# The first batch of a decoder layer in another order: score products among weight transposes, batch 2's quantising later

### Which function is being tuned?

```python
def act_quant(x):
    scale = jnp.max(jnp.abs(x)) / FP8_MAX        # over the whole tensor, all batches
    return (x / scale).astype(jnp.float8_e4m3fn), scale
qkv = jnp.einsum('bsh,hf->bsf', x, W_qkv)        # q, k, v: (4, 16 heads, 256, 16)
q8, q_scale = act_quant(q); k8, k_scale = act_quant(k); v8, v_scale = act_quant(v)
scores = jnp.einsum('bhqd,bhkd->bhqk', q8, k8) * (q_scale * k_scale) / sqrt(hd)
out = jnp.einsum('bhqk,bhkd->bhqd', softmax(scores), v8) * v_scale
x = _layernorm(x + out @ W_out + b_out)
...
sim = jnp.einsum('bhnd,bhmd->bnm', Q, K) / (sqrt(d) * H)   # from ctx_512, Wq, Wk
A = jax.nn.sigmoid(sim) * (sim >= top_k(sim, 76)[0][:, :, -1:])
x = _layernorm(x + (1 - gamma) * x + gamma * (A + A.T) / 2)
...
scores = x @ gate_w.T; ew, ei = top_k(scores, 2); ew = softmax(ew)
routed = sum over experts e of comb[t, e] * ((silu(x @ w_gate[e].T) * (x @ w_up[e].T)) @ w_down[e].T)
x = _layernorm(x + routed + sigmoid(x @ se_gate_w.T) * shared(x))
```

### What was edited?

The order of the work on each engine is changed up to batch 0's experts; what is computed stays. The maximum of the last block of keys is taken from its bank, not from the copy in SBUF, and ScalarE scales queries and keys after the first of two scale signals. Context similarities, weight transposes and score products alternate in another order on TensorE, and some of them take other banks; query scores run through the two token halves of a head pair before the next pair; the keys' semaphore covers a pair of heads instead of half of them. Batch 2's queries and keys get their rounders after batch 0's second norm, its queries are quantised and moved ahead of its keys. Rounds of batch 1's top-k are taken ahead of batch 0's experts.

```diff
-        plan(("sim", 2), "ST0")
-        plan(("sim", 3), "ST0")
         early = [("xt", 0), ("xt", 1), ("qk", 0), ("qk", 1), ("xt", 2), ("xt", 3)]
-        early += [("qk", n) for n in range(2, 8)] + [("v", n) for n in range(4)] + [("wt", n) for n in range(NWG)]
+        early += [("qk", n) for n in range(2, 8)] + [("v", n) for n in range(4)]
+        early += [("wt", n) for n in (0, 1, 2, 3, 8, 9)] + [("sim", 2), ("sim", 3)] + [("wt", n) for n in (4, 5, 7, 6)]
...
                 for hh in range(HG):
                     sp.dma_start(kmask[HD * hh:HD * (hh + 1), b % 2, hh:NH:HG, :],
-                                 k8[HD * hh:HD * (hh + 1), :, :]).then_inc(km_done[hh // 4], 16)
+                                 k8[HD * hh:HD * (hh + 1), :, :]).then_inc(km_done[hh // 2], 16)
...
             for b in range(B + 1):
-                if b + 2 < B:
+                if b == 0:
+                    move_queries(2)
+                    move_keys(2)
+                elif b + 2 < B:
...
             on_grid(1, 1)
+            pool.wait_ge(rounders_done[0], 2)
+            on_grid(0, 2)
             on_grid(1, 0)
-            on_grid(0, 2)
...
-                    on_grid(2, 1)
...
                     on_grid(2, 0)
+                    on_grid(2, 1)
...
-                act.wait_ge(scales_done, 2 if kind < 2 else 3)
+                act.wait_ge(scales_done, 1 if kind < 2 else 3)
...
             for n in range(2, 8):
+                if n == 7:
+                    act.wait_ge(last_peak, 1)
...
                     tanh_sim(0)
-            values_out(0)
...
             scale_qkv(0, 0)
-            for n in range(1, 4):
-                values_out(n)
+            values_out(0)
+            context_q(1)
+            weigh_sim(0)
+            values_out(1)
             scale_qkv(1, 1)
-            context_q(1)
+            values_out(2)
+            values_out(3)
+            weights_out(0)
+            scale_qkv(1, 0)
+            weights_out(1)
+            weights_out(2)
+            scale_qkv(0, 2)
+            weights_out(3)
+            weights_out(8)
+            weights_out(9)
+            maxima_out(0, 0)
+            exponentials(0, 0, 2)
+            weights_out(4)
+            exponentials(0, 2, 3)
             similarities(2)
-            scale_qkv(1, 0)
+            exponentials(0, 3, 4)
             similarities(3)
-            weigh_sim(0)
-            for n in range(6):
-                weights_out(n)
-            scale_qkv(0, 2)
-            for n in range(6, NWG):
-                weights_out(n)
-            maxima_out(0, 0)
-            exponentials(0, 0, 6)
+            exponentials(0, 4, 5)
+            weights_out(5)
+            weights_out(7)
+            exponentials(0, 5, 6)
+            weights_out(6)
...
             weights_out(NWG + 1)
+            scale_qkv(1, 2)
...
             attended(0, 0)
-            exponentials(0, 12, 14)
-            weights_out(NWG + 3)
-            exponentials(0, 14, NH)
+            exponentials(0, 12, NH)
+            maxima_out(1, 0)
             weights_out(NWG + 4)
-            gates_out()
-            scale_qkv(1, 2)
             attended(0, 1)
-            maxima_out(1, 0)
...
                 nxt, second = b + 1 < B, b + 2 < B
-                if second:
-                    scale_qkv(b + 2, 1)
-                    scale_qkv(b + 2, 0)
...
                     attention_across(0)
+                    weights_out(NWG + 3)
                     exponentials(1, 2, 4)
+                    scale_qkv(2, 1)
+                    scale_qkv(2, 0)
                     maxima_out(1, 1)
+                    gates_out()
...
                 hf, kind, g = n // 4, (n // 2) % 2, n % 2
+                if n == 7:
+                    src = full(dve, ("qk", n))
+                    dve.tensor_reduce(amax[:, kind, 2 * hf + g:2 * hf + g + 1], src[:, :], AX.X, ALU.max,
+                                      apply_absolute_value=True).then_inc(last_peak, 1)
+                    break
...
             after(m)
+            dve.wait_ge(last_peak, 1)
...
             dve.tensor_scalar(gdiag[:, :], ident[0:2, 0:2], gmax[:, 0:1], None, ALU.mult).then_inc(gmax_done, 1)
-            m = abs_max(2, 0, ("v", 0), vraw[:, 0:2, :].rearrange("p t c -> p (t c)"))
...
             quantize_first()
+            m = abs_max(2, 0, ("v", 0), vraw[:, 0:2, :].rearrange("p t c -> p (t c)"))
             m = abs_max(2, 1, ("v", 1), vraw[:, 2:4, :].rearrange("p t c -> p (t c)"))
+            topk_rounds(0, 6, 7)
             m = abs_max(2, 2, ("v", 2), vraw[:, 4:6, :].rearrange("p t c -> p (t c)"))
+            row_maxima(0, 0, 1)
...
             dve.tensor_reduce(amax3[:, 2:3], amax[:, 2, :], AX.X, ALU.max).then_inc(amax_done, 1)
+            row_maxima(0, 1, 2)
             src = full(dve, ("mx", 2))
             release(dve.tensor_reduce(gmaxv[:, :], src[0:1, 0:P], AX.X, ALU.max), ("mx", 2))
-            rounders(1, 1)
+            row_maxima(0, 2, 3)
...
             dve.reciprocal(inv3[:, 2:3], scale3[:, 2:3]).then_inc(scales_done, 1)
-            topk_rounds(0, 6, 7)
-            row_maxima(0, 0, 1)
+            rounders(1, 1)
+            row_maxima(0, 3, 8)
+            split_maxima(0, 0)
+            rounders(0, 2)
             rounders(1, 0)
-            row_maxima(0, 1, 9)
-            split_maxima(0, 0)
-            row_maxima(0, 9, 12)
-            rounders(0, 2)
-            row_maxima(0, 12, NSF)
+            row_maxima(0, 8, NSF)
             split_maxima(0, 1)
+            topk_rounds(0, 7, 8)
             row_maxima(1, 0, 2)
-            topk_rounds(0, 7, 8)
-            row_maxima(1, 2, 5)
             topk_rounds(0, 8, 9)
-            row_maxima(1, 5, 9)
+            row_maxima(1, 2, 4)
+            topk_rounds(0, 9, ROUNDS)
+            row_maxima(1, 4, 8)
             split_maxima(1, 0)
-            row_maxima(1, 9, 11)
-            topk_rounds(0, 9, ROUNDS)
             adjacency(0)
             rounders(1, 2)
-            row_maxima(1, 11, 13)
+            row_maxima(1, 8, 12)
...
                     heads_out(0)
-                    row_maxima(1, 13, NSF)
+                    row_maxima(1, 12, NSF)
                     split_maxima(1, 1)
-                    rounders_of_queries_and_keys(2)
...
                     norm2(0)
+                    rounders_of_queries_and_keys(2)
...
                     topk_rounds(1, 0, 2)
-                    topk_rounds(1, 2, cuts[2])
+                    topk_rounds(1, 2, 5)
...
                 if first == 0:
-                    if b < 2:
-                        pe.wait_ge(quantized[0], 2 * (b + 1))
-                    else:
+                    if b >= 2:
...
                 for i in range(first, last):
-                    g, t, hp = i // (2 * HG // 2), (i // (HG // 2)) % 2, i % (HG // 2)
+                    g, t, hp = i // (2 * HG // 2), i % 2, i // 2 % (HG // 2)
                     u = hp // 2
-                    if g == 0 and t == 0 and hp % 2 == 0:
-                        pe.wait_ge(km_done[u], 16 * 4 * (b + 1))
+                    if g == 0 and t == 0:
+                        pe.wait_ge(km_done[hp], 16 * 2 * (b + 1))
+                        if b < 2 and hp % 2 == 0:
+                            pe.wait_ge(quantized[0], 2 * b + u + 1)
...
-            values(0)
+            similarities(1)
             great_transpose(0, amax3[:, 0:2])
-            similarities(1)
...
             end_fill(pe.matmul(dst[:, 0:2], ones[0:2, :], gdiag[:, :], start=True, stop=True), ("mx", 1))
+            values(0)
+            context_q(1)
             for n in range(1, 4):
                 values(n)
-            context_q(1)
+            query_scores(0, 0, 2)
+            weights_across(0)
+            weights_across(1)
             great_transpose(2, amax3[:, 2:3])
-            similarities(2)
+            query_scores(0, 2, 3)
+            weights_across(2)
...
             end_fill(pe.matmul(dst[:, 0:1], ones[0:1, :], gmaxv[:, :], start=True, stop=True), ("mx", 3))
+            query_scores(0, 3, 4)
+            weights_across(3)
+            query_scores(0, 4, 5)
+            weights_across(8)
+            query_scores(0, 5, 7)
+            weights_across(9)
+            query_scores(0, 7, 10)
+            maxima_across(0, 0)
+            key_scores(0, 0)
+            key_scores(0, 1)
+            query_scores(0, 10, 12)
+            weights_across(4)
+            key_scores(0, 2)
+            query_scores(0, 12, 14)
+            similarities(2)
+            key_scores(0, 3)
+            query_scores(0, 14, NSF)
             similarities(3)
-            query_scores(0, 0, 2)
-            for n in range(NWG - 2):
-                weights_across(n)
-                query_scores(0, n + 2, n + 3)
-            weights_across(NWG - 2)
-            weights_across(NWG - 1)
-            query_scores(0, NWG, NWG + 1)
-            maxima_across(0, 0)
-            query_scores(0, NWG + 1, NWG + 2)
-            for n in range(NWG):
```

(75 more changed lines are left out.)

### What did one profiled run look like?

One profiled execution on the slowest core, in us unless ns is written; L12 is line 12 of the kernel. 1 busy time (PEld: TensorE's weight loads), 2 busy tenths in 40 slices (PEclk: granted clock), 3 DMA queues, 4 the chain that ended last, 5 costly groups with the idle time before them and its releaser, 6 DMA issues.

```text
span 235.3 us, 4072 instructions
## 1 busy us (share of the span) xinstructions
PE 216.1 (92%) x1380; PEld 157.7 (67%) x1380; DVE 183.9 (78%) x568; ACT 119.0 (51%) x211; POOL 94.6 (40%) x99
## 2 busy tenths in 40 slices
PE   7999997879989899799899999998998999999991
PEld 2554765736555568567656777875566999889980
DVE  6299689999989869999999889988965878562123
ACT  2444465789896871118965644667734411224100
POOL 8400037649045540432441526268292245122621
PEclk9999999999999999999999999999999999999999
DMA  4799100000000016000001060000000600006001
GB/s 136 248 356 307 62 8 14 24 0 3 0 3 5 19 29 202 0 0 3 1 24 28 0 221 29 0 1 0 3 0 20 207 22 1 3 24 223 4 0 45
DMA packets 12207, 13.39 MB, mean 57 GB/s; under 512 B 2445, under 2 KB 11418, under 8 KB 11674
## 3 DMA queue, kind: packets, MB, share of 16 engines
q1 hardware_dynamic: 12186, 13.13, 18.0%
HBM read 11.18 MB, written 1.09 MB: 52 GB/s over the span
## 4 chain that ended last, share of the span: by engine, by line
PE 45%; DVE 5%; ACT 4%; issue 3%; POOLq 0%; POOL 0%; ACTq 0%; DVEq 0%
PE MU L1319 11%; PE MG L1319 9%; PE MU L1332 4%; PE MG L1332 4%; PE AV L1276 3%; PE SA L1332 3%; PE ST L1261 3%; ACT wgu_expo_silu L636 2%; PE AV L1301 2%; PE SA L1242 2%; PE AV L1158 2%; DVE negm L898 2%; PE SA L1158 1%; PE AV L1352 1%; DVE work L823 1%
## 5 line engine op out<-in xcount | busy, mean ns | idle before, releaser
L470 POOL TENSOR_TENSOR wd_hid<-hid,cb 128x512 f32<-128x512 f32 x20 | 25.7, 1301 | 46.4 <-DMA cb<-comb_dram 25.2
L636 ACT ACTIVATE wgu_expo_silu<-ST,cexp 128x512 f32<-128x512 f32 x64 | 40.3, 687 | 8.0 <-PE ST L1261 8.0
L898 DVE TENSOR_REDUCE negm<-SA 128x2 f32<-128x512 f32 x64 | 41.0, 682 | 1.6 <-PE SA L1242 1.2
L664 ACT ACTIVATE wgu_expo_silu<-MG 128x512 f32<-128x512 f32 x20 | 12.0, 598 | 45.4 <-PE MG L1319 45.4
L417 POOL TENSOR_TENSOR qs<-qs,qm 128x512 f32<-128x512 f32 x11 | 14.0, 1272 | 48.7 <-DVE qm L869 39.5
L976 DVE TENSOR_TENSOR hid<-MU,wgu_expo_silu 128x512 f32<-128x512 f32 x20 | 13.8, 690 | 17.6 <-PE MU L1319 15.3
L1261 PE MATMUL ST<-qx,kmask 128*128 128x256 bf16 x128 | 23.0, 274 | 4.7 <-ACT wgu_expo_silu L636 2.8
L818 DVE MAX8 top<-work 128x8 f32<-128x256 f32 x72 | 26.7, 413 | 0.0
L823 DVE MATCH_REPLACE8 work<-top,work 128x256 f32<-128x256 f32 x64 | 25.7, 408 | 0.0
L447 POOL TENSOR_TENSOR rstd<-vare,halfneg 128x2 f32<-128x2 f32 (+1 forms) x16 | 10.2, 639 | 37.6 <-DVE vare L923 37.5
L1242 PE MATMUL SA<-kmask,qx 128*128 128x512 bf16 x64 | 21.9, 381 | 3.4 <-DVE negm L898 3.4
(11 more groups left out here) (212 smaller groups left out, 477.2 us busy)
## 6 DMA issues: line engine op xcount, KB each, us to landing
cb<-comb_dram SPq DMA_DIRECT2D x4, 1152.0 KB, 5.7
x_sb<-in_x_dram SPq DMA_DIRECT2D x2, 512.0 KB, 4.8
wgu_expo_silu<-in_L_ffn_w_gate_dram SPq DMA_DIRECT2D x1, 1024.0 KB, 8.7
wgu_expo_silu<-in_L_ffn_w_up_dram SPq DMA_DIRECT2D x1, 1024.0 KB, 8.7
wd_hid<-in_L_ffn_w_down_dram SPq DMA_DIRECT2D x2, 512.0 KB, 6.4
out_dram<-yo SPq DMA_DIRECT2D x8, 128.0 KB, 1.7
wqkv_avT_attn<-in_L_attn_W_qkv_dram SPq DMA_DIRECT2D x1, 512.0 KB, 5.1
kmask<-k SPq DMA_DIRECT2D x32, 16.0 KB, 1.8
```

What stands on the lines that cost most here:

```text
L470: pool.tensor_tensor(hid[:, 2 * f:2 * f + 2, :], hid1[:, n % RING, :, :], weight, ALU.mult).then_inc(hid_done, 1)
L636: release(act.activation(expo[:, h % ER, :, :], src[:, :].rearrange("p (t s) -> p t s", t=QT), ACT.Exp, scale=cexp[:, 0:1]), ("st", b, h))
L898: release(dve.tensor_reduce(negm[:, t, h:h + 2], src[:, :].rearrange("p (h s) -> p h s", h=2), AX.X, ALU.max, negate=True), ("s", b, i))
```

### What were the times without the change?

| what | value |
|---|---|
| median of three runs | 237.45 (236.42 to 237.47) |
| the profiled execution | 237.15 |
| its span | 235.3 |
| TensorE (PE) busy | 216.1, 92% |
| VectorE (DVE) busy | 183.9, 78% |
| ScalarE (ACT) busy | 119.0, 51% |
| GpSimd (POOL) busy | 94.6, 40% |
| granted TensorE clock | 0.999 of full speed |

### What did the forecast say?

The prediction took VectorE and TensorE in turn as the bound, row maxima pacing the first query scores. It summed -1.7 - 1.0 - 1.0 + 0.8, about -2.9 us, to 234.6 us, range 232.0 to 237.4.

### Did it help?

Change in run time: +1.6%.

The changed kernel took 241.19 us, median of four (240.65 to 241.33), against 237.46 for the kernel before on the same chip. The ratio, taken over all executions, is 1.0163, with a 95% interval of 1.0138 to 1.0187: 3.9 us slower (3.7 by the medians). The profiled execution has a span of 239.5 us (235.3 before), at a granted TensorE clock of 0.997. Instruction counts and busy times are nearly the same (TensorE 218.0 us, VectorE 185.5), so the loss is waiting.

What follows compares the result with a forecast made beforehand.

Steps and rivals of the forecast that it cites:

- step 3: Batch 0's experts: top-k rounds fill VectorE's 1.43 us wait, removing most of TensorE's 1.21 us wait at query scores, some 1 us.
- Step 1: Scale chain and first scores: first score products and VectorE's full stretch come some 1.5 to 2 us forward; -1.7 in the sum.
- Step 2: First key scores and heads' transposes: TensorE's waits of 1.25 and 1.02 us for ScalarE's copies shrink by about 1 us together.
- Step 4: Batch 2's first query scores: key transfers end near 91 us, scores may wait about 0.8 us; expert weights some 4 us later.
- The way to a slower end: Batch 2's late keys stop TensorE before its scores, expert weights' broadcast delays products out of the experts: about 239.5 us.

### Why was the prediction wrong?

The prediction was 234.6 us, 2.9 us faster; the kernel took 241.2 us, 3.9 us slower by the ratio to before (1.0163), outside the range of 232.0 to 237.4.

The main cause of the measured outcome is the place of batch 1's first query scores on TensorE. They stand behind key score 7 and batch 0's first attention products, so VectorE, which sets the pace by the row maxima, waits 2.86 us for them at 52.8 us. With these two products alone moved ahead of the transposes of the last maxima, the ratio to before fell from 1.0163 to 1.007, 2.2 us back, and the heads' transposes started at 66.11 instead of 68.15 us. With batch 1's first three query scores held back in the same way in the old kernel it became slower by 0.9%, with a wait of 2.73 us in the same spot. With the two products moved ahead, the transposes of batch 0's tokens started where they did before (79.06 against 79.04 us). So the other 1.7 us are lost behind them, where batch 2's queries and keys are now quantised (step 3).

**Step 1: the scales and the first scores come 1.5 to 2 us earlier, and this reaches the end.** The first half held: the scale came 1.27 us earlier, the first query score 3.5 us (35.01 against 38.48) and the first key score 4.8 us. The second half failed, and it is the step on which the sum rested. A head start at the first of a batch's maxima was taken as one for the whole chain. But key scores 8 to 15 need the second half of the maxima, and there it was gone. ScalarE's copy of that half, in the changed kernel and then in the kernel before:

```profile
52.97 0.73 ACT L629 COPY qx<-AV 8x256 bf16<-8x256 bf16 x2
```

```profile
52.98 0.74 ACT L625 COPY qx<-AV 8x256 bf16<-8x256 bf16 x2
```

It shrank in three places. First, part of the 4.8 us was order and not time: in the changed kernel VectorE casts the first half of the maxima after eight row maxima, before after nine, and it has two pairs of rounding operations behind that cast instead of one; it also waited 0.16 and 0.34 us for query scores that now alternate with other products, where it waited 0.15 us before. So the last of the sixteen maxima ended at 49.95 us against 52.04, 2.1 us earlier. Second, the cast of the second half took 1.16 us instead of 0.19, as it ran beside GpSimd's rounding of batch 1's queries (49.84 to 51.11 us), and 1.1 us were left. Third, when the transposes of these maxima were done, at 51.7 us, ScalarE still had an exponential and a weight copy to run in front of its copy. These three are read from the trace; no run took one of them away. Then came the wait of 2.86 us. Even with the scores moved forward, at most 0.3 us of a head start of over 4 us was left at the heads' transposes.

The Trainium skill, SBUF — State Buffer, section Who interferes with whom, states that VectorE and GpSimd share one pair of ports as an exclusive lock: casts in a two-port mode contend for it, tensor-tensor operations with both inputs in SBUF contend with a GpSimd instruction that reads SBUF, and reductions on trn2 never do. The traces agree, though they don't show the mode: casts took 0.95 to 1.30 us instead of 0.17 to 0.19 and ended with a GpSimd operation, and a row maximum beside GpSimd (49.27 us) stayed at 0.68 us.

**Step 2: TensorE's waits for ScalarE's copies of the maxima shrink by 1 us together.** They did: 1.25 became 0.92 us at the first key scores and 1.02 became 0.17 at the heads' transposes. The saving was not a saving of time, since TensorE gained new waits in between, 1.3 us for row maxima and 0.8 us for a copy of maxima between 50 and 66 us, where it waited 0.4 us in all before.

**Step 3: top-k rounds fill VectorE's wait of 1.43 us before the experts and take 1 us off TensorE's wait.** Right alone, wrong together. With batch 2's quantising put back and the rounds kept, TensorE's waits for row maxima from 86 to 112 us were 0.4 us, against 1.6 us in the kernel before and with the rounds put back too, and the median was 0.7 us under that of the latter (239.89 against 240.6 us, intervals that overlap). In the changed kernel they were 2.2 us: the term of -1.0 came out as a loss. With the late quantising, GpSimd's rounding ran beside the router, whose two small operations took 1.02 and 0.95 us instead of 0.23 and 0.17. The rounds then began that much later, and the first hidden product started 4.71 us after the first up product, against 2.97 us with the quantising put back and 2.00 us before.

**Step 4: batch 2's keys come late, 0.8 us.** The routing weights' first use did slip, from 94.40 to 100.46 us, 3 us more than the first up product did. With the late quantising and the early rounds alone in the old kernel TensorE stood 0.82 us at the first scores of batch 2. In the changed kernel, whose first scores need two key transfers and not four, it doesn't stand there: the term of 0.8 us measured nothing. The price of the late quantising was rather the contention of step 3, which the sum left out. Its gain was not in the sum either: with the quantising put back in the kernel with the scores moved forward, the rounders delayed the first residual by 0.67 us and the tokens by 0.96 us.

The way to a slower end that was named, keys and expert weights so late that TensorE stands, is not what happened: the larger loss begins at 52.8 us, over 30 us before them.

One thing is left open. With the scores forward and batch 2's quantising and the top-k rounds put back in their old places, 0.6% remain over before, 0.98 us in the medians. In the traces the same 0.98 us lie between the heads, at 66.15 us in both, and the tokens, at 80.02 against 79.04 us. The traces name a candidate that no run took away: in the new order four of batch 1's row maxima stand behind the heads' output on VectorE, before there were three. One more takes 0.69 us, and VectorE waits 0.22 us for it, so that the cast behind them starts at 70.97 us against 69.98 and all that follows, the rounders too, is as late. With the late quantising VectorE waits 0.61 us for the projection just there, so that the new order can cost less with it.

### What carries over to other kernels?

A head start is worth only what the last input of the next stage inherits: follow the engine that sets the pace, here VectorE by its row maxima, across every batch boundary, and check in the new order that the next batch's first input is issued before that engine runs dry. On an in-order engine two short products put behind one waiting product can cost five times their own length: 2.2 us here, for products that held TensorE for 0.43 us (55.25 to 55.68). And when work is moved to another engine's free time, look at which small operations run beside it.

### What did the runs show of the hardware?

- Tiny VectorE operations stretch to the end of a GpSimd tensor-tensor operation: 16 elements a partition cast in 1.16 and 1.30 us instead of 0.18, a pair of subtractions of 2 elements a partition in 1.02 us instead of 0.23, a scaling of 2 elements in 1.10 us instead of 0.23.
- The granted TensorE clock can fall without a long gap. In the profile of the changed kernel with the first scores forward and batch 2's quantising and the top-k rounds put back, the busy times of one stretch were (window, length, TensorE, weight loads, VectorE, ScalarE, GpSimd, clock):

```profile
83.00:86.40 3.40, 3.40 (x11) 2.69 (x11) 3.16 (x19) 1.20 (x3) 0.94 (x1) 0.57 0.18 43
```

  The mean clock was 0.57; from 83 to 85 us it was at 0.50 of full speed, the 1.2 GHz level, and eight products of the experts took 3.38 us instead of 1.89. Ahead of it TensorE had stood 0.77 and 0.34 us at 79.3 and 81.1 us. In the profile of the changed kernel with only the quantising put back it was at 0.76 from 44 to 46 us and at 0.50 from 46 to 48, and TensorE had been busy for 4.06 us of the six from 40 to 46, its longest wait 0.92 us. The changed kernel with the quantising and the top-k rounds put back was busy for only 3.49 us of the same six and kept 1.00, so what decides between them is not shown.
